# Rewriting the two layer-norm phases of a hybrid attention and routed-FFN kernel

**Profile.** How to read it: one execution, slowest core, us unless ns; L and a number is a source line. 1 busy time by engine, 2 the same in 40 slices (tenths; PEclk the granted TensorE clock), 3 DMA queues, 4 the chain that set the end, 5 groups by cost and what they waited for, 6 DMA issues and landing times. The chain is left out here.

```text
span 4313.4 us, 80320 instructions
## 1 busy us (share of the span) xinstructions
PE 3630.6 (84%) x21272; PEld 1796.3 (42%) x21272; DVE 2919.1 (68%) x7388; ACT 2202.3 (51%) x3813; POOL 830.7 (19%) x1032
## 2 busy tenths in 40 slices
PE   2389999989998888579638999999999999996697
PEld 1244444444444444346423443343333443332465
DVE  5366656666666566577347888788778888885773
ACT  3134444444444444544233777676666666776441
POOL 2211211111111111046300111111111111110464
PEclk7589988889988899789866999899999999998798
DMA  4432222222222222023224222121222222220134
GB/s 145 88 77 64 64 74 74 72 71 65 72 70 64 68 73 51 28 77 91 69 106 73 64 71 71 59 70 64 65 64 64 64 64 76 65 51 21 64 123 126
DMA packets 148656, 310.60 MB, mean 72 GB/s; under 512 B 36004, under 2 KB 75816, under 8 KB 142120
## 3 DMA queue, kind: packets, MB, share of 16 engines
q1 hardware_dynamic: 135976, 272.20, 22.3%
q0 software_dynamic: 12288, 33.57, 2.8%
HBM read 185.97 MB, written 117.45 MB: 70 GB/s over the span
## 5 line engine op out<-in xcount | busy, mean ns | idle before, releaser
L936 DVE TENSOR_REDUCE b_part_max<-b_ps_m 128x1 f32<-128x512 f32 x2048 | 1271.4, 682 | 265.4 <-PE b_ps_m L772 256.1
L867 ACT ACTIVATE b_pt<-b_ps_s 128x512 f32<-128x512 f32 x2048 | 1073.4, 602 | 364.2 <-PE b_ps_s L825 359.1
L867 ACT ACTIVATE a_pt<-a_ps_s 128x1024 f32<-128x1024 f32 (+3 forms) x768 | 590.6, 809 | 499.8 <-PE a_ps_s L738 271.0
L825 PE MATMUL b_ps_s<-b_qst,b_kst 50*128 50x512 f32 x2048 | 721.9, 466 | 55.4 <-ACT b_pt L867 33.3
L772 PE MATMUL b_ps_m<-b_kst,b_qst 48*128 48x512 f32 x2048 | 708.6, 472 | 30.1 <-DMA b_kst<-b_k_scratch 20.2
L932 DVE CUSTOM_DVE_ANT_0 a_junk<-a_ps_m,above 128x128 bf16<-128x128 f32 (+3 forms) x1024 | 474.7, 487 | 258.7 <-PE a_ps_m L772 249.1
L844 PE MATMUL b_ps_c<-b_pt,b_v 128*32 128x512 f32 x4096 | 572.4, 638 | 13.3 <-ACT b_pt L867 12.2
L772 PE MATMUL a_ps_m<-a_kst,a_qst 48*128 48x512 f32 (+3 forms) x1536 | 510.3, 452 | 54.3 <-DMA a_kst<-a_k_scratch 21.0
L825 PEld LDWEIGHTS b_ps_s<-b_qst,b_kst 50*128 50x128 f32 x2048 | 322.4, 194 | 433.5 <-ACT b_pt L867 324.4
L772 PEld LDWEIGHTS b_ps_m<-b_kst,b_qst 48*128 48x128 f32 x2048 | 330.1, 198 | 311.8 <-DVE b_part_max L936 163.0
L825 PE MATMUL a_ps_s<-a_qst,a_kst 50*128 50x512 f32 (+3 forms) x1536 | 393.4, 412 | 66.8 <-DMA a_qst<-a_mparts 56.6
(11 more groups left out here) (178 smaller groups left out, 4370.3 us busy)
## 6 DMA issues: line engine op xcount, KB each, us to landing
a_qst<-a_q_scratch SPq DMA_DIRECT2D x384, 64.0 KB, 2.9
a_kst<-a_k_scratch SPq DMA_DIRECT2D x192, 128.0 KB, 3.3
b_qst<-b_q_scratch SPq DMA_DIRECT2D x384, 64.0 KB, 2.9
b_kst<-b_k_scratch SPq DMA_DIRECT2D x192, 128.0 KB, 3.2
ht_scratch<-n_hts SPq DMA_DIRECT2D x16, 1024.0 KB, 3.8
a_ht<-ht_scratch SPq DMA_DIRECT2D x16, 1024.0 KB, 4.8
b_ht<-ht_scratch SPq DMA_DIRECT2D x16, 1024.0 KB, 4.9
xs<-in_x SPq DMA_DIRECT2D x8, 1024.0 KB, 5.3
```

The lines of the kernel that those rows point to most:

```text
L825: mm = nc.tensor.matmul(ps_s[:, score_bank(part, pos, hp, s), lo:HALF], k_rows(s, KS + PARTS, b3, hp, kt * P, P), q_rows(s, KS + PARTS, b3 ...
L867: nc.scalar.activation(pt[:, kt % 2, hp, s:s + k, lo:HALF], ps_s[:, bank:bank + k, lo:HALF], ACT.Exp).then_inc(S["exp_done"], 1)
L936: nc.vector.tensor_reduce(dst, o[:, 0:keys], AX_X, ALU.max).then_inc(done, 1)
```

**Starting point.**

| what | us |
|---|---|
| median of three runs (lowest, highest) | 4326.8 (4311.73, 4347.6) |
| the profiled execution's own time | 4315.18 |
| its span | 4313.4 |
| first norm phase, from the first load of x to the first load of gate weights | 10.71 to 126.78 |
| first store of a transposed batch | 53.72 |
| L119, statistics of one batch (8 tiles) on VectorE | 2.7 |
| L139, normalising one batch (8 tiles) on VectorE | 2.67 |
| L182, 16 transposes of one batch on TensorE | 4.03 |
| each ScalarE table load, two per batch in a norm phase | 1.28 |
| L122, a small VectorE addition on 128x8, second norm phase | 0.17 |
| the same L122 at 65.68, first norm phase | 2.19, to 67.87 |
| gates: first matmul, last gate on VectorE, scaled gates back from DRAM | 131.96, 141.0, 154.8 |

**Computes.**

```python
def _layernorm(x, axis=-1, eps=1e-05):
    m = jnp.mean(x, axis=axis, keepdims=True)
    v = jnp.var(x, axis=axis, keepdims=True)
    return (x - m) / jnp.sqrt(v + eps)
...
        xm = x.mean(axis=1)
        policy_w = jax.nn.softmax(jax.nn.gelu(xm @ sw1.T + sb1, approximate=False) @ sw2.T + sb2, axis=-1)
        hid = jax.nn.gelu(jnp.einsum('bd,pcd->bpc', xm, pw1) + pb1, approximate=False)
        gates = jax.nn.softmax(jnp.einsum('bpc,phc->bph', hid, pw2) + pb2, axis=-1)
        head_gates = jnp.einsum('bp,bph->bh', policy_w, gates)
        scores = scores * head_gates[:, :, None, None]
        attn = jax.nn.softmax(scores, axis=-1)
...
    x = x + attn_a(_layernorm(x))
    x = x + ffn(_layernorm(x))
    x = x + attn_b(_layernorm(x))
    x = x + ffn(_layernorm(x))
```

**Change tried.** Both norm phases are unrolled and work in groups of one, one, two, two and two batches. A group's statistics are combined at once; ScalarE makes one Sqrt for a group, and VectorE a reciprocal and the same refinement. The statistics of the next group come ahead of the scales of this one. Of a batch's eight tiles VectorE normalises four and ScalarE four. h and the PSUM buffer are doubled. In the first norm phase SyncE issues all eight loads of x and then the six gate weight loads without a wait. The additions of bo to x move out of the norm phase into the gates phase, where GpSimd does all eight in a row.

```diff
-    x_here, linked, stats, rstd, h_ready, filled, ht_ready, stored, ht_sent, bo_added = (
-        sem(tag + n) for n in ("x_here", "linked", "stats", "rstd", "h_ready", "filled", "ht_ready",
-                               "stored", "ht_sent", "bo_added"))
+    x_here = [sem(f"{tag}x_here{b}") for b in range(B)] if x_in is not None else None
+    linked, varied, rooted, scaled, h_dve, h_act, filled, ht_ready, ht_sent = (
+        sem(tag + n) for n in ("linked", "varied", "rooted", "scaled", "h_dve", "h_act", "filled", "ht_ready",
+                               "ht_sent"))
+    GROUPS = [[0], [1], [2, 3], [4, 5], [6, 7]]
+    ON_DVE = T // 2
     with ExitStack() as ctx:
 ...
+        h = sb("h", [P, 2, T, D])
+        st = sb("st", [P, 2, 2 * T, 6])
 ...
         hts = sb("hts", [P, 2, KD, L])
-        psT = ctx.enter_context(nc.psum_tensor(tag + "psT", [P, KD, L], F32))
+        psT = ctx.enter_context(nc.psum_tensor(tag + "psT", [P, 2, KD, L], F32))
         block = ctx.enter_context(nc.Block())
 
         @block.sync
         def _(sp):
             if x_in is not None:
-
                 for b in range(B):
                     sp.dma_start(xs[:, b * T:(b + 1) * T, :],
-                                 x_in[b].rearrange("(t p) d -> p t d", p=P)).then_inc(x_here, 16)
-                    sp.wait_ge(x_here, b * 16 + 16)
-            sp.sem_inc(ht_sent, 16)
+                                 x_in[b].rearrange("(t p) d -> p t d", p=P)).then_inc(x_here[b], 16)
+                gates.load(sp)
             for b in range(B):
-                sp.wait_ge(ht_ready, b * 2 + 2)
+                sp.wait_ge(ht_ready, b * KD + KD)
                 sp.dma_start(C.ht_dram[b], hts[:, b % 2]).then_inc(ht_sent, 16)
-                sp.wait_ge(ht_sent, b * 16 + 32)
+                sp.wait_ge(ht_sent, b * 16 + 16)
+            if x_in is not None:
+                for b in range(B):
+                    sp.wait_ge(x_here[b], 16)
 
         @block.vector
         def _(dve):
-            def variances(b):
-                link = Links(dve, linked, b * 7)
-                if x_in is not None:
-                    dve.wait_ge(x_here, b * 16 + 16)
-                for t in range(T):
-                    ins = nc.vector.bn_stats(st[:, t, :], xs[:, b * T + t, :])
+            link = Links(dve, linked)
+            part = lambda g, i: st[:, g % 2, 0:len(GROUPS[g]) * T, i]
+
+            def variances(g):
+                at = lambda a: a[:, GROUPS[g][0] * T:(GROUPS[g][-1] + 1) * T]
+                for i, b in enumerate(GROUPS[g]):
+                    if x_in is not None:
+                        dve.wait_ge(x_here[b], 16)
+                    for t in range(T):
+                        ins = nc.vector.bn_stats(st[:, g % 2, i * T + t, :], xs[:, b * T + t, :])
                 link(ins)
 
-                nc.vector.tensor_tensor(msum[:], st[:, :, 1], st[:, :, 4], ALU.add)
-                nc.vector.tensor_tensor(t1[:], st[:, :, 1], st[:, :, 4], ALU.subtract)
-                link(nc.vector.tensor_tensor(var[:], st[:, :, 2], st[:, :, 5], ALU.add))
-                link(nc.vector.scalar_tensor_tensor(t1[:], t1[:], 0.25, t1[:], ALU.mult, ALU.mult))
-                nc.vector.scalar_tensor_tensor(var[:], var[:], 1.0 / D, t1[:], ALU.mult, ALU.add).then_inc(stats, 1)
-
-            def normalise(b):
-                link = Links(dve, linked, b * 7 + 3)
-                dve.wait_ge(rstd, b + 1)
-                dve.wait_ge(stats, b + 1)
-
-                link(nc.vector.scalar_tensor_tensor(t1[:], r0[:], -0.5, r0[:], ALU.mult, ALU.mult))
-                link(nc.vector.scalar_tensor_tensor(t1[:], var[:], EPS, t1[:], ALU.add, ALU.mult))
-                link(nc.vector.scalar_tensor_tensor(rs[:], t1[:], 1.5, r0[:], ALU.add, ALU.mult))
-                link(nc.vector.scalar_tensor_tensor(nmr[:], msum[:], -0.5, rs[:], ALU.mult, ALU.mult))
-                wait_past(dve, filled, b * 4)
-                for t in range(T):
-                    nc.vector.tensor_scalar(h[:, t, :], xs[:, b * T + t, :], rs[:, t:t + 1], nmr[:, t:t + 1],
-                                            ALU.mult, ALU.add).then_inc(h_ready, 1)
-
-            def each(b):
-                normalise(b)
-                variances(b + 1)
+                nc.vector.tensor_tensor(at(msum), part(g, 1), part(g, 4), ALU.add)
+                nc.vector.tensor_tensor(at(t1), part(g, 1), part(g, 4), ALU.subtract)
+                link(nc.vector.tensor_tensor(at(var), part(g, 2), part(g, 5), ALU.add))
+                link(nc.vector.scalar_tensor_tensor(at(t1), at(t1), 0.25, at(t1), ALU.mult, ALU.mult))
+                nc.vector.scalar_tensor_tensor(at(var), at(var), 1.0 / D, at(t1), ALU.mult, ALU.add).then_inc(varied, 1)
+
+            def scales(g):
+                at = lambda a: a[:, GROUPS[g][0] * T:(GROUPS[g][-1] + 1) * T]
+                dve.wait_ge(varied, g + 1)
+                dve.wait_ge(rooted, g + 1)
+
+                link(nc.vector.reciprocal(at(r0), at(root)))
+                link(nc.vector.scalar_tensor_tensor(at(t1), at(r0), -0.5, at(r0), ALU.mult, ALU.mult))
+                link(nc.vector.scalar_tensor_tensor(at(t1), at(var), EPS, at(t1), ALU.add, ALU.mult))
+                link(nc.vector.scalar_tensor_tensor(at(rs), at(t1), 1.5, at(r0), ALU.add, ALU.mult))
+                nc.vector.scalar_tensor_tensor(at(nmr), at(msum), -0.5, at(rs), ALU.mult, ALU.mult).then_inc(
+                    scaled, 1)
+                dve.wait_ge(scaled, g + 1)
+
             variances(0)
-            peel_first(dve, B - 1, each)
-            normalise(B - 1)
+            for g in range(len(GROUPS)):
+                if g + 1 < len(GROUPS):
+                    variances(g + 1)
+                scales(g)
+                for b in GROUPS[g]:
+                    wait_past(dve, filled, (b - 1) * KD)
+                    for t in range(ON_DVE):
+                        i = b * T + t
+                        nc.vector.tensor_scalar(h[:, b % 2, t, :], xs[:, i, :], rs[:, i:i + 1], nmr[:, i:i + 1],
+                                                ALU.mult, ALU.add).then_inc(h_dve, 1)
 
         @block.scalar
         def _(act):
-            def inverse_roots(b):
-                act.wait_ge(stats, b + 1)
-                nc.scalar.activation(lnv[:], var[:], ACT.Ln, bias=C.eps[:]).then_inc(stored, 1)
-                act.wait_ge(stored, b + 1)
-                nc.scalar.activation(r0[:], lnv[:], ACT.Exp, scale=-0.5).then_inc(rstd, 1)
+            def roots(g):
+                at = lambda a: a[:, GROUPS[g][0] * T:(GROUPS[g][-1] + 1) * T]
+                act.wait_ge(varied, g + 1)
+                nc.scalar.activation(at(root), at(var), ACT.Sqrt, bias=C.eps[:]).then_inc(rooted, 1)
+
+            def normalise(g, b):
+                act.wait_ge(scaled, g + 1)
+                wait_past(act, filled, (b - 1) * KD)
+                for t in range(ON_DVE, T):
+                    i = b * T + t
+                    nc.scalar.activation(h[:, b % 2, t, :], xs[:, i, :], ACT.Identity, scale=rs[:, i:i + 1],
+                                         bias=nmr[:, i:i + 1]).then_inc(h_act, 1)
 
             def read_turned(b):
-                wait_past(act, ht_sent, b * 16)
+                wait_past(act, ht_sent, (b - 1) * 16)
                 for k in range(KD):
-                    act.wait_ge(filled, b * 4 + 2 * k + 2)
-                    accum = None if gates is None else gates.xsum[:, k, bass.ts(b, 1)]
-                    nc.scalar.activation(hts[:, b % 2, k, :], psT[:, k, :], ACT.Identity,
+                    act.wait_ge(filled, b * KD + k + 1)
+                    accum = None if gates is None else gates.xsum[:, k, b:b + 1]
+                    nc.scalar.activation(hts[:, b % 2, k, :], psT[:, b % 2, k, :], ACT.Identity,
                                          accum_out=accum).then_inc(ht_ready, 1)
 
-            def each(b):
-                read_turned(b)
-                inverse_roots(b + 1)
-            inverse_roots(0)
-            peel_first(act, B - 1, each)
+            roots(0)
+            for g in range(len(GROUPS)):
+                if g + 1 < len(GROUPS):
+                    roots(g + 1)
+                for b in GROUPS[g]:
+                    normalise(g, b)
+                    if b:
+                        read_turned(b - 1)
             read_turned(B - 1)
 
         @block.tensor
         def _(pe):
-            def each(b):
+            for b in range(B):
+                wait_past(pe, ht_ready, (b - 1) * KD)
                 for k in range(KD):
-                    for half in range(2):
-                        pe.wait_ge(h_ready, b * T + (half + 1) * TH)
-                        if half == 0:
-                            wait_past(pe, ht_ready, b * 2)
-                        for i in range(TH):
-                            t = half * TH + i
-                            mm = nc.tensor.transpose(psT[:, k, t * P:(t + 1) * P], h[:, t, k * P:(k + 1) * P],
```

(94 more changed lines are left out.)

**Predicted.** Norm and gates phases stand between barriers, so their changes reach the end directly; VectorE at 5.3 us a batch bounds the norm pipelines. Savings of 32 + 45 less 9 for gates give 68 us: 4326.8 to 4259, range 4236 to 4287.

**Outcome.** Run time went down by 1.3%.

The changed kernel takes 4272.1 us (median of 4 runs, 4265.9 to 4285.3) against 4328.1 us before (4 runs, 4311.7 to 4347.6): ratio 0.9874, 95% interval 0.9846 to 0.9902, faster by 1.3%. The forecast was 4259 us in a range of 4236 to 4287. The profiled execution of the changed kernel has a span of 4271.9 us.

What follows compares the result with a forecast made beforehand.

Steps and rivals of the forecast that it cites:

- Second norm phase: 62 us forecast: Second norm phase: stages overlap, eight batches at 5.3 us plus 9 and 11 us give 62 us, 32 less than 94.
- VectorE at 5.3 us a batch: Norm phases: VectorE's 2.7 us of statistics, 1.35 of normalising and about 1.2 of small operations set the pace per batch.
- 9 us of filling: Second norm phase: 9 us until the first batch flows, added to the eight batches.
- 11 of draining: Second norm phase: 11 us of copies, store and barrier behind the last batch.
- 4 x 0.59: Norm phases: ScalarE's four tiles at 0.59 us each, part of its 4.4 us a batch with two copies at 1.02.
- First norm phase: 71 us forecast: First norm phase: same schedule plus 5.5 us for first x and 3 of accumulator reads, 71 us instead of 116.
- Gates phase: 38 us forecast: Gates phase: GpSimd's eight bo additions take 36 us and stretch the gate chain; 38 us, 9 more than 28.9.
- The forecast's own counter-case: Gate chain waits behind all eight additions, phase 53 us; norm pipeline 7 us a batch; 4302 us. Chance of within 1%: 0.13.

**Why the prediction was right in direction and range, and where its sum was off.**

**Main cause.** The kernel is 56 us faster (4328.1 to 4272.1) because the two norm phases, which no other work overlaps, became pipelines: 121.3 to 64.9 us from the first load of x to the first gate matmul, and 93.7 to 59.8 us from the first statistics of the second norm phase to the load behind it. Parts of the change were undone one at a time, all else of it kept. With one buffer of h and one of PSUM again, the two stretches took 84.2 and 76.9 us and the kernel 4303.5 instead of 4272.1: the second buffers are worth 19.3 and 17.1 us. With each load of x waited for again, the first stretch took 80.4 us and the kernel 4289.5: the early loads are worth 15.5. With Ln and Exp back in place of Sqrt the stretches took 66.4 and 61.4: the choice of function is worth 1.5 and 1.6. These parts leave 20.1 of the first 56.4 us and 15.2 of the second 33.9. In the first, 5.2 us of that are the loads of the gate weights, which the first gate matmul no longer waits for, and about 8 the additions of the bias bo, by what they cost when put back. The rest goes with what was not run apart: roots taken a group ahead, half of the normalising on ScalarE, operations made for two batches at once.

One part of the change lost time: beside the additions of bo the gates stretch grew by 26.9 us. Put back behind each batch of the new norm phase they cost 8.1 us there and nothing in the gates, and the kernel took 4246.9 us, 25 less than the change as it stands.

**Second norm phase: 62 us forecast, 59.8 measured.** The step was VectorE at 5.3 us a batch as the limit, plus 9 us of filling and 11 of draining. The limit held for the first half only. VectorE's statistics of two batches begin at 2130.80 and 2140.57, 4.9 us a batch; from 2147.75 on ScalarE works without a gap at 3.8 us a batch, VectorE waits for transposes, and the last copies wait for a store. ScalarE's four tiles take 2.07 us, not 4 x 0.59. VectorE was done 43.4 us after its first statistics, near the 42.4 of eight batches, with the filling inside: the forecast counted those 9 us twice. What came behind took 16.4 us and not 11. The total is so right in part by luck, one term 9 us too large and the others 6.4 too small.

**First norm phase: 71 us forecast, 64.9 measured.** It was the same sum plus 5.5 us for the first x and 3 for the reads of ScalarE's accumulator. The first x took 5.9 us, from 10.63 to the statistics at 16.52. VectorE was done 43.2 us later, and 15.8 us came behind: as in the second phase, so that the accumulator reads cost nothing that shows, and the filling stood twice here too.

**Gates phase: 38 us forecast, 50.6 measured.** This is the term that was mis-sized, by 12.6 us. The step read: GpSimd needs 36 us, the chain stretches as well, 38 in all. It took GpSimd's total as the limit and put the chain beside it, with 2 us left for all that follows. But seven operations of the chain wait for one addition each. In the trace they took 2.38, 4.48, 3.58, 4.41, 4.43 and, two in one row, 8.87 us, 28.2 together, where without the additions they take 1.5. The first of them falls into the second addition; so seven operations used up the seven additions that were left, and the chain ended with the last, 35.8 us after the first gate matmul. That the two numbers are equal is chance. The trips through DRAM and the end of the phase, 14.8 us, come behind. The forecast's own counter-case said 53 us for this phase, on the ground that the chain waits behind all eight additions; in effect it did. With the additions left out the stretch fell to 23.7 us and the kernel took 4243.1. Cut into 32 pieces, with as much work for GpSimd, the last gate came after 14.8 us instead of 35.8, the stretch was 39.9 and the kernel 4262.4. That is about the 38 of the forecast, which holds only where the pieces are small.

That these 12.6 us are close to the 13 by which 4272 misses 4259 is chance as well: the norm phases won 8 us more than forecast, the medians show 7.4 us less than the three stretches give, and the kernel before took 4328.1 in place of the 4326.8 that the forecast started from.

The Trainium skill, "SBUF — State Buffer", section "Who interferes with whom", says that GpSimd and VectorE share one port pair, that an operation of VectorE with two SBUF inputs or in a two-port mode (`tensor_scalar` can be in one) needs it, and that whichever comes second is blocked for the whole instruction of the other. The rows agree: the addition with one input from PSUM took 0.20 us and the reciprocal 0.17 in the midst of the additions, and with the additions put back into the norm phase sixteen statistics took 5.31 us beside one. One row does not agree: beside the 32 pieces a scaling of a 128x16 tile took 10.62 us, about nine pieces and not one.

**Not in the forecast: the attention phases.** Their code is untouched, but the difference of medians, 56.0 us, is 7.4 less than the three rewritten stretches give (56.4 + 33.9 - 26.9), and in the traced pair attention A was 8.4 and attention B 14.3 us longer. For B the time goes with the granted clock. In the traced pair the load of its last batch comes 1535.4 and 1536.0 us after its first, so 13.7 of the 14.3 us arise behind it; and over eight traces of kernels with the same attention code, the three with a granted clock of 0.98 in the last 100 us of B took 1734.1 to 1737.4 us for it, the five with 0.81 to 0.90 took 1742.6 to 1749.7. Why the clock differs is not shown. The kernel before is among the first three, but so are two variants of the changed kernel; it goes with the execution and not, as far as eight traces show, with the change. For A the one trace of the kernel before has 1636.7 us and the seven of changed kernels 1643.8 to 1654.8, with a mean granted clock of 0.89 or 0.90 in all eight; whether the change does that, or one trace is too few, stays open.

**What to carry to other kernels.**

A phase between barriers that runs serially over its batches is worth rewriting even at 5% of the span, since all of what it wins reaches the end; here second buffers and loads issued ahead of the stores were worth 15 to 19 us each, and with them in place the choice of function under 2. Before GpSimd work is moved beside a chain of small VectorE operations, count the operations of that chain that read two SBUF inputs or are `tensor_scalar`: each can cost the length of one GpSimd instruction, and one here cost nine, so long GpSimd instructions belong beside statistics, matmuls or ScalarE work, or have to be cut into short ones. Where a moved piece of work becomes as long as the phase that takes it in, price the phase as the whole piece and then all that follows the chain, here 15 us, and ask first whether the piece costs less where it stands.

**What the runs showed of the hardware that was not expected.**

- Between two additions of 4.5 us exactly one of the VectorE operations that wait for them got through, so that seven operations of 0.2 us took 28.2 us; others, a reciprocal of 0.17 us for one, ran beside the additions.
- With 32 additions of about 1.2 us, most operations waited for one of them, but the scaling of a 128x16 tile waited 10.62 us, until all were done. Nothing here explains why that one wasn't let in between.
- The granted clock fell to 0.50 (1.2 GHz) while TensorE was busy: in the changed kernel's trace it was 0.97 from 3849.1 to 3869.1 us, with TensorE busy 19.0 of the 20 us in 118 matmuls, and 0.50 from 3869.1 to 3889.1, with TensorE busy 19.5 in 72. VectorE, busy 15.2 us in the first stretch, was busy 0.7 in the second. The five traces whose clock in the last 100 us of attention B was 0.81 to 0.90 took 5 to 16 us longer for that phase than the three with 0.98, about as much as one of the larger parts of this change is worth.
